# First attention with the keys on the partitions of the scores

## The edit

A tile of scores now has 128 keys on the partitions and 512 columns, the 256 queries of both heads, and 13 tiles make a pair. ScalarE copies each tile from its bank (a ring of four) to SBUF; VectorE takes a running maximum over the tiles, reading the banks. TensorE turns the 128 x 512 running maximum, VectorE reduces it to one negated maximum a query, and TensorE spreads that over all partitions into a bank. VectorE adds it to the stored tiles, two at a time, and ScalarE takes the exponentials in place, four tiles at a time. These are already turned as the value matmuls need them. GpSimd adds the tiles into one of 512 columns, and TensorE sums that over the partitions against a column of ones. The loops are written out over 64 pairs, in three stages that overlap; the context of the next batch element is loaded and turned ahead, in a second buffer, and the query matmuls read M in place. The tiles of the setup lie in the second score buffer.

```diff
-    Mr = sb("Mr", [P, 2, 2 * D])
-    prob = sb("prob", [P, 2, KT * P])
-    pT = [[sb(f"pT{s}{h}", [P, KT, LQ]) for h in range(2)] for s in range(2)]
+    SP = sb("SP", [P, NB, KT, 2 * LQ])
+    mxk = sb("mxk", [P, 2, 2 * LQ])
...
+    def partial_sums(n):
+        pool.wait_ge(ex, 4 * n + 2)
+        nc.gpsimd.tensor_tensor(acc[:], piece(n, 0).rearrange("p t q -> p (t q)"),
+                                piece(n, 1).rearrange("p t q -> p (t q)"), ALU.add).then_inc(psum_done, 1)
+        pool.wait_ge(ex, 4 * n + 3)
+        pool.wait_ge(psum_done, 5 * n + 1)
+        nc.gpsimd.tensor_tensor(acc[:], piece(n, 2).rearrange("p t q -> p (t q)"), acc[:], ALU.add).then_inc(psum_done, 1)
...
+            nc.tensor.matmul(bank[0:w, :], cTh[:, b, k], qh[:, n % 2, :], start=True, stop=False)
+            nc.tensor.matmul(bank[0:w, :], cTh[:, b, k], ql[:, n % 2, :], start=False, stop=False)
+            nc.tensor.matmul(bank[0:w, :], cTl[:, b, k], qh[:, n % 2, :], start=False, stop=True).then_inc(s_mm, 1)
...
-                        last = nc.tensor.transpose(tb[g % 2][0:w, i * P:(i + 1) * P],
-                                                   prob[:, k % 2, kt * P:kt * P + w], identf[:])
...
+    for n in range(NP + 2):   # TensorE
+        now, prev, old = n < NP, 1 <= n <= NP, n >= 2
+        if now:
+            for t in GROUPS[0]:
+                scores(n, t)
+        if prev:
+            spread_maxima(n - 1)
+        if old:
+            values(n - 2, 2)
+        if prev:
+            make_v(n - 1, 2)
+        if now:
+            for t in GROUPS[1]:
+                scores(n, t)
+        if old:
+            values(n - 2, 3)
+        if n + 1 < NP:
+            make_q(n + 1)
+        if prev:
+            make_v(n - 1, 3)
...
+        if now:
+            for t in GROUPS[2]:
+                scores(n, t)
+        if old:
+            denominators(n - 2)
+        if prev:
+            values(n - 1, 0)
...
+        if now:
+            make_v(n, 0)
+            scores(n, KT - 1)
+        if old:
+            project(n - 2)
+        if prev:
+            values(n - 1, 1)
+        if now:
+            make_v(n, 1)
...
+            turn_maxima(n)
...
+    def score_copy(n, t):   # ScalarE
+        act.wait_ge(s_mm, KT * n + t + 1)
...
+        nc.scalar.copy(SP[0:w, n % NB, tile_slot(t), :], ring[(KT * n + t) % RING][0:w, :]).then_inc(s_ev, 1)
+
+    def exps(n, j):
+        act.wait_ge(sub, 7 * n + min(2 * j + 2, 7))
+        tiles = piece(n, j).rearrange("p t q -> p (t q)")
+        nc.scalar.activation(tiles, tiles, ACT.Exp).then_inc(ex, 1)
...
+    def maxima(n, tiles):   # VectorE
+        for t in tiles:
+            dve.wait_ge(s_ev, KT * n + t + 1)
...
+            nc.vector.tensor_tensor(mxk[0:w, n % 2, :], bank[0:w, :], other, ALU.max).then_inc(mx, 1)
+
+    def subtract(n, i):
+        dve.wait_ge(m_mm, n + 1)
+        first = 2 * i
+        m, w = min(2, KT - first), width(first)
+        tiles = SP[0:w, n % NB, first:first + m, :]
+        nc.vector.tensor_tensor(tiles, tiles, pM[0:w, :].unsqueeze(1).broadcast_to([w, m, 2 * LQ]), ALU.add).then_inc(sub, 1)
...
+        if now:
+            maxima(n, [1, 2, 3])
+        if prev:
+            for i in range(3):
+                subtract(n - 1, i)
+        if now:
+            maxima(n, [4, 5, 6, 7])
+        if n + 1 < NP:
+            q_low(n + 1)
+        if prev:
+            for i in range(3, 7):
+                subtract(n - 1, i)
+        if now:
+            maxima(n, [8, 9, 10, 11])
...
+        if old:
+            denominator(n - 2)
+        if now:
+            maxima(n, [12])
+        if old:
+            add(n - 2)
+        if now:
+            cross(n)
```

More of the change, by code:

```diff
@@ L211, in layer0_attention @@
         rot = sb("rot", [P, KT, D])
[L212 to L218, removed]
+        ring = [ctx.enter_context(nc.psum_tensor(f"S{i}", [P, 512], F32)) for i in range(RING)]
+        pM = ctx.enter_context(nc.psum_tensor("pM", [P, 512], F32))
+        pT = ctx.enter_context(nc.psum_tensor("pT", [P, 512], F32))
         pO = ctx.enter_context(nc.psum_tensor("pO", [P, 512], F32))
@@ L222, in layer0_attention @@
         (setup_sync, setup_sync_masks, setup_vector, setup_vector_masks, setup_scalar, setup_tensor), m_ev = layer0_setup(
-            nc, ctx, *setup_in, [S[:, c, :] for c in range(NCH)] + [tb[0], tb[1], pO, pX])
+            nc, ctx, SP[:, 1, :, :].rearrange("p t q -> p (t q)"), *setup_in, ring + [pM, pT, pO, pX])
         w_in, tok_in = sem("w_in0"), sem("tok_in")
-        m_in = [sem(f"m_in{i}") for i in range(2)]
-        zeroed = sem("zeroed")
         ct_mm, ct_ev, ct_hi, ct_lo = sem("ct_mm"), sem("ct_ev"), sem("ct_hi"), sem("ct_lo")
@@ L240, in layer0_attention @@
-        den_s, den_r, added = sem("den_s"), sem("den_r"), sem("added")
-        kv_banks = [tb[0], tb[1], tb[0]] + [pO] * (len(KVG) - 3)
-        KV_BESIDE = [[3], [4], [5], list(range(6, len(KVG)))]
+        padded, zeroed = sem("padded"), sem("zeroed")
+        KV_AT = {2: [0, 1], 3: [2, 3], 4: [4, 5], 5: [6]}
+        CTX_AT = {0: 0, 1: 1, 5: 2, 6: 3}
+        KV_POOL_AT = {6: "bias", 7: "rest"}
         block = ctx.enter_context(nc.Block())
-        NU = NP0 * UNITS
-        VALUES_AT = {0: 0, 1: 1, 2: 2}
@@ L253, in layer0_attention, with after, tile_slot, piece @@
[L253 to L262, removed]
+        def after(eng, semaphore, count):
+            if count > 0:
+                eng.wait_ge(semaphore, count)
+        def tile_slot(t):
+            return t
+        def piece(n, j):
+            lo, hi = GROUPS[j][0], GROUPS[j][-1]
+            return SP[0:width(hi), n % NB, tile_slot(lo):tile_slot(hi) + 1, :]
@@ L274, in _, with load @@
             sp.dma_start(sink[:], sin_k).then_inc(w_in, 16)
-            setup_sync_masks(sp)
[L276 to L295, removed]
+            def load(b):
+                sp.dma_start(tok[:, 0:KT - 1, :],
+                             ctx_in[b, 0:(KT - 1) * P, :].rearrange("(t p) d -> p t d", p=P)).then_inc(tok_in, 16)
+                sp.dma_start(tok[0:LAST, KT - 1, :], ctx_in[b, (KT - 1) * P:LK, :]).then_inc(tok_in, 16)
+            load(0)
+            setup_sync_masks(sp)
+            sp.wait_ge(ct_mm, NG)
+            load(1)
+            for b in range(B):
+                if b + 2 < B:
+                    sp.wait_ge(ct_mm, (b + 2) * NG)
+                    load(b + 2)
                 sp.wait_ge(kv_done, b + 1)
-                sp.dma_start(kv_dram[ds(b, 1)].rearrange("b p n -> p (b n)"),
-                             kv[:].rearrange("p t n -> p (t n)")).then_inc(kv_out, 16)
-            sp.wait_ge(kv_out, 1 + 16 * B)
+                sp.dma_start(kv_dram[b], kv[:].rearrange("p t n -> p (t n)")).then_inc(kv_out, 16)
+            sp.wait_ge(kv_out, 16 * B)
         @block.gpsimd
@@ L308, in _, with key_value_bias @@
             half = HD1 // 2
-            with pool.Fori(0, B) as b:
+            W = 2 * LQ
+            def partial_sums(n):
[5 more added lines that the diff above has]
+                nc.gpsimd.tensor_tensor(acc[:], piece(n, 2).rearrange("p t q -> p (t q)"), acc[:], ALU.add).then_inc(psum_done, 1)
+                pool.wait_ge(psum_done, 5 * n + 2)
+                nc.gpsimd.tensor_tensor(acc[:, 0:2 * W], acc[:, 0:2 * W], acc[:, 2 * W:4 * W], ALU.add).then_inc(psum_done, 1)
+                pool.wait_ge(psum_done, 5 * n + 3)
+                after(pool, d_mm, n - 1)
+                nc.gpsimd.tensor_tensor(dsum[:, n % 2, :], acc[:, 0:W], acc[:, W:2 * W], ALU.add).then_inc(psum_done, 1)
+                pool.wait_ge(psum_done, 5 * n + 4)
+                pool.wait_ge(ex, 4 * n + 4)
+                nc.gpsimd.tensor_tensor(dsum[0:LAST, n % 2, :], dsum[0:LAST, n % 2, :],
+                                        piece(n, 3).rearrange("p t q -> p (t q)"), ALU.add).then_inc(psum_done, 1)
+            def key_value_bias(b):
                 pool.wait_ge(kv_ev, (b + 1) * len(KVG))
@@ L322, in _ @@
                 nc.gpsimd.tensor_tensor(kv[:, :, 0:D], kv[:, :, 0:D], rot[:], ALU.add).then_inc(kv_done, 1)
+            for n in range(NP):
+                partial_sums(n)
+                b, p = n // NP0, n % NP0
+                if KV_POOL_AT.get(p) == "bias":
+                    key_value_bias(b)
+                if KV_POOL_AT.get(p) == "rest":
+                    key_turn(b)
         @block.tensor
         def _(pe):
-            pe.sem_inc(ct_mm, 1)
-            pe.sem_inc(q_mm, 1)
-            pe.sem_inc(y_mm, 1)
@@ L329, in _, with scores @@
             setup_tensor(pe)
             pe.wait_ge(w_in, 8 * 16)
-            def make_q(b, p, slot, nbefore):
-                pe.wait_ge(m_in[slot], 8 * (b * NP0 + p - slot) + 16)
-                pe.wait_ge(y_add, 1 + nbefore)
+            pe.wait_ge(zeroed, 2)
+            def scores(n, t):
+                if t == 0:
+                    pe.wait_ge(q_lo, n + 1)
+                    if n % NP0 == 0:
+                        pe.wait_ge(ct_lo, n // NP0 + 1)
```

(249 more changed lines are left out.)

315 lines of the change are left out of this document (89 added, 226 removed).

## The program it belongs to

```python
var = jnp.mean(jnp.square(hidden_states), axis=-1, keepdims=True)
normed = hidden_states * jax.lax.rsqrt(var + EPS) * norm_w
q = split_heads(normed @ wq)
k = split_heads(key_value_states @ wk)
v = split_heads(key_value_states @ wv)
scores = jnp.einsum('bhqd,bhkd->bhqk', q, k)
attn = jax.nn.softmax(scores.astype(jnp.float32), axis=-1).astype(scores.dtype)
ctx = jnp.einsum('bhqk,bhkd->bhqd', attn, v)
ctx = ctx.transpose(0, 2, 1, 3).reshape(b, q_len, N_HEADS * D_KV)
return hidden_states + ctx @ wo
```

## Where the time went without the edit

| | before |
|---|---|
| median of three runs | 2843.75 us (2843.15 to 2844.05) |
| profiled execution, its own time | 2848.8 us |
| span of its profile | 2847.0 us |
| TensorE busy over the span | 2723.0 us (96%) |
| VectorE, ScalarE, GpSimd busy | 1919.3, 1717.8, 320.6 us |
| 60 to 1840 us: TensorE, VectorE, ScalarE busy | 1728.49, 1143.17, 1013.60 of 1780 us |
| granted TensorE clock in that stretch | 0.99 of full speed |

### Profiler output for the unedited kernel

How to read it: one execution, slowest core, us unless ns; L and a number is a source line. 1 busy time by engine, 2 the same in 40 slices (tenths; PEclk the granted TensorE clock), 3 DMA queues, 4 the chain that set the end, 5 groups by cost and what they waited for, 6 DMA issues and landing times. The chain is left out here.

```text
span 2847.0 us, 56869 instructions
## 1 busy us (share of the span) xinstructions
PE 2723.0 (96%) x20328; PEld 1968.1 (69%) x20328; DVE 1919.3 (67%) x4052; ACT 1717.8 (60%) x3991; POOL 320.6 (11%) x391
## 2 busy tenths in 40 slices
PE   7999999999999999999999999499879999999998
PEld 6888888887888888888888888366544444444444
DVE  5666665665666666666666666777788877787772
ACT  4555555555655655555555555166427777777775
POOL 0100200200200200200200200422230110110100
PEclk9999999999999999999999999799959999999998
DMA  2010010010010010010010000000100000000000
GB/s 76 5 41 4 6 41 4 6 41 4 6 37 6 6 39 6 6 39 6 6 39 4 9 28 0 15 1 0 59 25 1 25 26 25 25 24 2 1 1 24
DMA packets 34778, 51.10 MB, mean 18 GB/s; under 512 B 4200, under 2 KB 31216, under 8 KB 32624
## 3 DMA queue, kind: packets, MB, share of 16 engines
q1 hardware_dynamic: 34672, 49.61, 5.3%
HBM read 26.53 MB, written 14.68 MB: 14 GB/s over the span
## 5 line engine op out<-in xcount | busy, mean ns | idle before, releaser
L636 DVE TENSOR_REDUCE mx<-S 128x1 f32<-128x402 f32 x1024 | 572.4, 572 | 410.8 <-PE S L348 408.5
L532 ACT ACTIVATE prob<-S,negm 128x402 f32<-128x402 f32 (+1 forms) x1024 | 604.7, 594 | 249.5 <-DVE negm L639 248.1
L1808 DVE TENSOR_REDUCE ca_mxc<-ca_ring 128x1 f32<-128x402 f32 x1024 | 531.7, 569 | 134.2 <-PE ca_ring L1644 119.4
L439 PE MATMUL tb<-identf,prob 128*128 128x128 f32 (+1 forms) x3328 | 503.8, 274 | 4.8 <-ACT prob L532 4.8
L1742 ACT ACTIVATE ca_pT<-ca_st 128x1024 f32<-128x1024 f32 (+1 forms) x416 | 421.0, 1025 | 108.2 <-PE ca_st L1658 105.3
L439 PEld LDWEIGHTS tb<-identf,prob 128*128 128x128 f32 (+1 forms) x3328 | 407.9, 140 | 83.5 <-issue 24.2
L540 ACT COPY pT<-tb 128x512 f32<-128x512 f32 (+1 forms) x512 | 215.5, 421 | 379.9 <-PE tb L439 379.9
L346 PE MATMUL S<-cTh,qh 128*128 128x402 f32 x1024 | 428.1, 418 | 11.0 <-ACT prob L532 6.6
L645 DVE COPY pT<-tb 128x512 f32<-128x512 f32 x512 | 349.2, 682 | 112.5 <-PE tb L439 112.5
L372 PE MATMUL pO<-pT,V 128*64 128x256 f32 (+1 forms) x3328 | 399.7, 385 | 0.0
L348 PE MATMUL S<-cTl,qh 128*128 128x402 f32 x1024 | 356.5, 348 | 0.0
(11 more groups left out here) (220 smaller groups left out, 3039.1 us busy)
## 6 DMA issues: line engine op xcount, KB each, us to landing
kv_scratch<-kv SPq DMA_DIRECT2D x8, 1664.0 KB, 6.6
ca_kvb<-kv_scratch SPq DMA_DIRECT2D x8, 1664.0 KB, 7.2
Mr<-M SPq DMA_DIRECT2D x64, 128.0 KB, 2.0
ctx_tok<-in_ctx SPq DMA_DIRECT2D x8, 768.0 KB
out<-xs SPq DMA_DIRECT2D x4, 256.0 KB, 2.3
wq_sb<-in_L_xattn_wq SPq DMA_DIRECT2D x1, 512.0 KB, 4.1
wk_sb<-in_L_xattn_wk SPq DMA_DIRECT2D x1, 512.0 KB, 5.0
wv_sb<-in_L_xattn_wv SPq DMA_DIRECT2D x1, 512.0 KB, 5.1
```

The costliest lines, as they stand in the source:

```text
L439: last = nc.tensor.transpose(tb[g % 2][0:w, i * P:(i + 1) * P], prob[:, k % 2, kt * P:kt * P + w], identf[:])
L532: nc.scalar.activation(prob[:, k % 2, c * CH:c * CH + CH - lo], S[:, c, lo:CH], ACT.Exp, bias=negm[:, k % 2:k % 2 + 1], accum_out=dens[:, ...
L636: nc.vector.reduce_max(mx4[:, k % 2, c:c + 1], S[:, c, 0:CH], AX.X).then_inc(mx_c, 1)
L1808: nc.vector.reduce_max(mxc[:, t % 2, qt, j, c:c + 1], bank(("M", t, m))[:, 0:CH], AX.X).then_inc(r_dve, 1)
```

## Measured

The edit cost 6.7% of the run time.

| | before | after |
|---|---|---|
| median of four runs | 2843.9 us (2843.15 to 2844.4) | 3033.48 us (3030.63 to 3035.67) |
| ratio to before | | 1.0666, 95% interval 1.0648 to 1.0685 |
| span of the profile | 2847.0 us | 3031.9 us |
| self attention begins (its first statistics on VectorE) | 1792.8 us | 1980.3 us |

The change made the kernel 6.7% slower. The next layer begins 187.5 us later and the span is 184.9 us longer, so the loss lies wholly in the first attention. (In the kernel before, VectorE's last addition of that stage ends at 1,792.4 us: it ends there, and not at about 1,820 us.)

A forecast was written before the change was run, and what follows sets the result against it. TensorE, busy 98% of the first attention, was taken to set the old pace. From 2,844 us, about 110 saved over 64 pairs, less 15 to 20 for two draining passes, gave 2,755 us, range 2,650 to 2,870.

The forecast's parts named there:

- 25 to 26 us a pair, 1.5 to 2 saved, about 110 us over 64: First attention: forecast time of a pair of heads after the change, its saving per pair, and the saving over 64 pairs.
- the walk: First attention: one pair followed through in-order queues and a four-bank ring, with waits between engines, giving 25 to 26 us.
- the old 27.6 us: First attention before the change: time of one pair, taken from 174 reductions filling 300 us; 64 pairs about 1,760 us.
- the stated range: Whole kernel: 2,650 to 2,870 us around the predicted 2,755 us.
- Durations and engine sums: First attention, per pair: operation times and engine loads, TensorE 22 to 24 us, VectorE 20, ScalarE 18, GpSimd 16.
- TensorE's written terms: Per pair: 48 of 52 transposes go, 4.3 us; scores cost about the same; turning, spreading maxima and summing denominators add 1.7.
- the 0.9 estimated: ScalarE's exponentials in the first attention: 6,200 columns a pair at about 0.9 ns a column, marked as an estimate.
- Draining passes: End of the first attention's pipeline: two extra passes that give back some 15 to 20 us of the saving.
- The way to slower that was named: GpSimd's reads stretch VectorE by a fifth, or handovers cost more: about 29 us a pair, near 2,930 us; slower overall 0.23.

## Review

### Why the prediction was wrong

Call a pair plain when it carries neither keys and values of the second layer nor any part of the next batch element's context; these two are the side work of the stage.

**The main cause.** The kernel became slower (3033.48 us against 2843.9) because the side work was put into the ordered queues of the new pipeline, where its round trips between the engines stall every later operation. With that work left out the same kernel took 2737.26 us, 296.2 less. With all work kept and only ScalarE's copies of the keys and values moved ahead of a block of exponentials it took 2925.65 us, 107.8 less: so much was order and not work. The kernel before carried the same side work, and its matmuls waited 16.3 us in all (60 to 1,800 us); those of after waited 276.3 us (60 to 1,960 us).

**The account.** Plain pairs did gain: 25.0 us against 26.2, 76 us over the 63 distances from one pair's end to the next. The side work took 69 us above plain pairs before (mean distance 27.3 us) and 308 us after (29.9), 239 more. Filling and draining the pipeline took 24 more. Together that is the 187.5 us by which the next layer begins later.

**The step that failed: "25 to 26 us a pair, 1.5 to 2 saved, about 110 us over 64".** A pair was walked through the queues, and the walk, as it is told, names no wait of the keys or the context. That put the price of the side work's waits at nothing; it was 42.4 us in a batch element of after above eight plain pairs, against 9.4 before. The saving was mis-sized too: the old 27.6 us is an average in which the side work is spread over the pairs, and the new 25 to 26 is a pair without it. Plain against plain it was 26.2 to 25.0, so 1.2 us, not 1.5 to 2. (Nor do the written numbers agree: 27.6 less 25 to 26 is 1.6 to 2.6.) With the side work at its old price the kernel would have come to about 2,790 us, an estimate from these sums and inside the stated range: the waits broke the forecast.

**The kind of wait that was missed.** In pairs 2 to 4 of the eight of a batch element, which carry two groups of keys each, TensorE's second group waits 3.35 us for ScalarE to empty the bank, behind exponentials that wait for VectorE. The stall delays the scores, VectorE waits 3.69 us for them, and TensorE comes back at the lower level of its clock (three score matmuls at a granted 0.50; the pairs as a whole 0.89 to 0.95). With the copies moved ahead 22 of these 24 pairs took 27.0 us at a granted 1.00.

**Durations and engine sums: right in the main.** The forecast per pair was 22 to 24 us for TensorE, 20 for VectorE, 18 for ScalarE, 16 for GpSimd; a plain pair of after has 23.2, 18.1, 15.8 and 13.3 us busy, and GpSimd, whose 16 included key work, 16.5 on the mean of a batch element. TensorE's written terms (27.6 less 4.3, plus 0.3 and 1.7) add up to about 25, not 22 to 24, again with the side work in the 27.6. A maximum took 691 ns, an addition of 1,024 columns 1.21 us, and exponentials 0.94 ns a column (1.92 us for 2,048), near the 0.9 estimated. Plain pairs also bear out the walk itself: they take 25.0 us. That no engine needs more than the old 27.6 us was true on the mean and settled nothing.

**Draining passes: right without the side work.** 15 to 20 us were allowed. From the last pair's end to the next layer it was 15.2 us before and 30.5 in the run without side work, 15.3 more. In after it was 43.4, 28.3 more: VectorE idles 11.0 us of it after its last addition, while GpSimd finishes the last keys (1974.4 us) and they are sent out (the next layer's first transfer is issued at 1980.2).

**The way to slower that was named: near the size by luck, and wrong in form.** It was that GpSimd stretches VectorE's operations by a fifth, or that each handover costs more than allowed, to about 29 us a pair. The mean was 29.9 us, but for another reason. The handovers of a plain pair cost no more than allowed (25.0 us). VectorE's maxima and additions, which have one operand in PSUM, did not stretch: 448 additions had a median of 1.21 us and none took over 1.22. The split of the context, whose operands all lie in SBUF, did: the subtraction of 1,601 columns took 6.00 us beside GpSimd's sums and 1.83 us before the change. With the split in four pieces a 512-column cast took 4.08 us and the subtraction 2.73; with the same pieces read from the PSUM bank each took 0.69 us and the kernel 81.5 us less (2879.35 against 2960.8). The Trainium skill, "SBUF — State Buffer", section "Who interferes with whom", says that a VectorE instruction with two SBUF inputs contends with a GpSimd instruction that reads SBUF, that a cast in one of its two-port modes contends with GpSimd too, that the one to start second is then fully blocked, and that a VectorE instruction with at most one SBUF input, outside those modes, does not contend. This case's trace agrees, with 2.73 and 4.08 against 0.69 us; in which mode the cast ran, no run shows.

**Pair 7, the last of a batch element.** Its 35.2 us hold two things. VectorE splits the next context there, 7.7 us, of which 4.8 are above its lengths before the change (1.00 and 1.83 us). And the reciprocal that TensorE's projection needs stood behind that split: put ahead, the pair took 30.9 us and the kernel 22.3 us less.

**What stays open.** The best order that was run, with the key and value copies first and the split in pieces read from the bank, took 2879.35 us, still 1.0% more than before. Pairs with keys take 27.0 us there and pairs with context up to 29.4, against 25.0, and TensorE still waits 83.3 us in all for the reciprocal before it turns the context and 38.1 us for a value copy before the keys. Those waits were not taken away one by one. Nor was the clock held up by itself; without the side work some pairs still showed 26.6 in place of 25.0 us at a granted clock of 0.94.

### What to carry to other kernels

In a software pipeline over engines with ordered queues, walk every kind of pass, not the plain one, and compare like with like: a plain pass with a plain one, side work with side work. A small piece of work that needs two engines in turn costs its place in both queues, and a wait of 3.35 us here cost 4 to 5 us a pair. Put a bank's copy ahead of any operation that itself waits, and what another engine waits for ahead of any long block. When GpSimd gets a steady load from SBUF, look for VectorE's operations with all operands in SBUF, and read from PSUM where the data passes through it.

### What the runs showed of the hardware

- With the split in pieces from SBUF, an operation ended just behind the GpSimd sum that it met: a 512-column cast of 3.76 us ended 0.29 us after the sum did. A subtraction of 65 columns that started 0.1 us after the start of a sum of 4.5 us took 4.5 us itself; the cast of 65 columns ahead of it, in the gap between two sums, took 0.2. Here the length of such an operation was set by what GpSimd was running, not by its own size.
- GpSimd is held up as well: its sum of 1,024 columns took 3.81 us beside the split and 2.37 us otherwise.
- TensorE's granted clock fell also where no side work was done: in the run without it, two neighbouring pairs had 0.93 and 0.94, and the second took 26.6 us, the first 25.0. TensorE's one wait in each of them was 1.66 us, for the reciprocal.
